# Selecting the first layer's weights: half of them by a gather from memory instead of by VectorE and GpSimd

**Profile.** How to read it: one execution, slowest core, us unless ns; L and a number is a source line. 1 busy time by engine, 2 the same in 40 slices (tenths; PEclk the granted TensorE clock), 3 DMA queues, 4 the chain that set the end, 5 groups by cost and what they waited for, 6 DMA issues and landing times.

```text
span 157.4 us, 2616 instructions; the slowest of 8 cores (156.6 to 157.4 us)
## 1 busy us (share of the span) xinstructions
PE 150.3 (95%) x830; PEld 129.4 (82%) x830; DVE 92.0 (58%) x134; ACT 73.4 (47%) x125; POOL 72.1 (46%) x64
## 2 busy tenths in 40 slices
PE   5889999999999999999999999999999999999991
PEld 4679999888888888888878888888887888888880
DVE  1789437845889938314269973151521284869881
ACT  3034793575417474039983430443423112696560
POOL 3683068648981978750089831333323040025302
PEclk9999999999999999999999999999999999999998
DMA  3949889993959994451006024010000000000113
GB/s 92 286 130 325 202 231 249 282 324 122 256 121 207 293 282 156 104 162 71 0 5 195 0 74 92 4 52 0 0 0 2 4 0 0 0 0 0 71 67 133
DMA packets 6860, 18.09 MB, mean 115 GB/s; under 512 B 1232, under 2 KB 1760, under 8 KB 6592
## 3 DMA queue, kind: packets, MB, share of 16 engines
q1 hardware_dynamic: 5008, 11.52, 25.4%
q0 software_dynamic: 1696, 6.37, 14.5%
q10 hardware_dynamic: 144, 0.04, 0.2%
HBM read 16.88 MB, written 1.05 MB: 114 GB/s over the span
## 4 chain that ended last, share of the span: by engine, by line
PE 74%; issue 6%; DMA 5%; ACT 4%; POOL 4%; DVE 3%; POOLq 1%; ACTq 0%; DVEq 0%
PE turn L928 43%; PE xp L928 21%; PE rank L928 8%; DMA w3raw<-w3t,idx 3%; DMA idt<-ids 2%; POOL w3raw L400 2%; POOL actr L417 2%; ACT w3h L605 2%; ACT bdh L493 1%; PE xp L1018 1%; PE turn L937 1%; DVE w0sel L698 1%; POOLq L101 1%; ACT actr L493 1%; DVE w0pick L350 1%
## 5 line engine op out<-in xcount | busy, mean ns | idle before, releaser
L928 PE MATMUL turn<-xth,wgh 128*128 128x512 f32 (+1 forms) x88 | 34.6, 393 | 0.0
L928 PE MATMUL turn<-xth,wgl 128*128 128x512 f32 (+1 forms) x88 | 34.5, 392 | 0.0
L928 PE MATMUL turn<-xtl,wgh 128*128 128x512 f32 (+1 forms) x88 | 34.3, 390 | 0.0
L417 POOL TENSOR_TENSOR actr<-actf,actr 128x512 fp32r<-128x512 f32 (+1 forms) x11 | 16.5, 1504 | 27.6 <-ACT actr L493 27.6
L928 PE MATMUL xp<-wdh,actr 128*128 128x512 f32 (+3 forms) x98 | 28.2, 371 | 0.4 <-POOL actr L417 0.4
L693 DVE TENSOR_TENSOR actf<-turn,sil 128x512 f32<-128x512 f32 (+1 forms) x11 | 7.6, 688 | 31.7 <-PE turn L928 30.1
L417 POOL TENSOR_TENSOR btl<-btraw,bth 128x512 fp32r<-128x512 f32 (+1 forms) x11 | 15.6, 1418 | 16.7 <-ACT bth L493 16.7
L675 DVE TENSOR_TENSOR wgl<-wgraw,wgh 128x1024 fp32r<-128x1024 f32 (+1 forms) x11 | 16.2, 1469 | 8.4 <-ACT wgh L493 8.2
L521 ACT ACTIVATE sil<-turn 128x512 f32<-128x512 f32 (+1 forms) x11 | 6.6, 596 | 29.8 <-PE turn L928 29.8
L928 PEld LDWEIGHTS xp<-wdh,actr 128*128 128x128 f32 (+1 forms) x98 | 17.3, 189 | 3.3 <-issue 0.5
L928 PEld LDWEIGHTS turn<-xtl,wgh 128*128 128x128 f32 (+1 forms) x88 | 16.3, 185 | 3.8
(11 more groups left out here) (155 smaller groups left out, 277.4 us busy)
## 6 DMA issues: line engine op xcount, KB each, us to landing
wgraw<-wgu_t SPq DMA_DIRECT2D x10, 512.0 KB
wdraw<-wd_t SPq DMA_DIRECT2D x10, 256.0 KB
xraw<-x SPq DMA_DIRECT2D x2, 512.0 KB, 6.0
out<-fo SPq DMA_DIRECT2D x3, 256.0 KB, 2.0
wgraw<-wgu_t SPq DMA_DIRECT2D x1, 384.0 KB
w0raw<-w0t SPq DMA_DIRECT2D x1, 272.0 KB, 3.5
b1raw<-b1t SPq DMA_DIRECT2D x1, 256.0 KB
a1raw<-a1t SPq DMA_DIRECT2D x1, 256.0 KB
```

The costliest lines, as they stand in the source:

```text
L417: nc.gpsimd.tensor_tensor(dst, src, f(high), ALU.subtract).then_inc(s, 1)
L928: return nc.tensor.matmul(dst, stat, mov, start=start, stop=stop, skip_group_check=True)
```

**Timings so far.**

| what | value |
|---|---|
| median of 3 runs | 159.29 us |
| the profiled execution | 159.05 us |
| its span on the slowest core | 157.4 us |
| TensorE (PE) busy | 150.3 us (95%) |
| VectorE (DVE) busy | 92.0 us (58%) |
| GpSimd (POOL) busy | 72.1 us (46%) |
| PE busy from 16 to 32 us | 15.98 of 16 us |
| pick on VectorE, group 0 and group 2 | 0.73 and 1.10 us |
| both picks on GpSimd, from 5.21 | 3.05 us |
| sum on VectorE, group 0 | 0.72 us |
| spread to `w0i`, group 0 | 0.33 us |
| gather of `aguraw`, issue to landing, median | 5.6 us |

**Computes.**

```python
x = x + L0(x)     # per sequence: W = weights[condition] (16 kinds of 32x32); einsum('bct,bcd->bdt', x, W)
x = x + L1(x)     # rank-16 adapter of 8, chosen per sequence, over 512 features
x = x + L2(x)     # gate/up/down MLP, 512 -> 1376 -> 512, with rank-16 adapters of 16, chosen per sequence
x = x + L3(x)     # per-session 32 -> 64 gelu -> 32 over channels, with masks
```

**Modification.** W0 of groups 2 and 3 is no longer picked and summed. GpSimd gathers the 32 wanted values of each partition from a new table `w0r` in memory (row = kind x 32 + channel), by an index `idx0` that VectorE computes first of all; VectorE adds the identity, column 16 of `w0raw`. Groups 0 and 1 are both picked by VectorE. The index for L2's gathers, `idx2`, is computed after the sums of groups 0 and 1, and GpSimd waits for it behind its two new gathers.

```diff
-POOL_PICK = (1, 3)
+PICKED = 2
@@ tiles
+        idx0 = sb("idx0", [P, G - PICKED], I32)
+        w0got = place("w0got", [P, G - PICKED, CH], F32)
@@ GpSimd
-            pool.wait_ge(d_w0, 16)
-            pool.wait_ge(s_chosen0, 1)
-            for g in POOL_PICK:
-                pick_w0(nc.gpsimd, g).then_inc(s_pick_pool, 1)
             pool.wait_ge(s_idx, 1)
+            for i in range(G - PICKED):
+                gather(w0got[:, i, :], w0r, idx0, i, d_w0got[i])
+            pool.wait_ge(s_idx, 2)
             pool.wait_ge(d_x[0], 16)
             for q in range(Q):
                 gather(aguraw[:, q, :], agu_t, idx2, q, d_agu[q])
@@ VectorE
+            def w0_add(g):
+                dve.wait_ge(d_w0got[g - PICKED], 16)
+                nc.vector.tensor_tensor(w0sel[:, g, :], w0got[:, g - PICKED, :], w0raw[:, :, NA0], ALU.add).then_inc(s_summed, 1)
@@
-            indices(idx2, I_C2, Q, I_P2, RK)
+            indices(idx0, I_C0 + PICKED, G - PICKED, I_P0, CH)
+            (chosen0, now for two groups, after idx0)
             dve.wait_ge(d_w0, 16)
             dve.wait_ge(s_chosen0, 1)
-            pick_w0(nc.vector, 0).then_inc(s_pick_dve, 1)
+            pick_w0(0).then_inc(s_pick, 1)
             w0_sum(0)
+            pick_w0(1).then_inc(s_pick, 1)
             w0_plus(0)
             w0_sum(1)
-            pick_w0(nc.vector, 2).then_inc(s_pick_dve, 1)
+            indices(idx2, I_C2, Q, I_P2, RK)
             w0_plus(1)
-            w0_sum(2)
-            w0_sum(3)
+            w0_add(2)
+            w0_add(3)
             w0_plus(2)
             w0_plus(3)
```

More of the change, by code:

```diff
@@ L61 @@
 I_KIND = I_CD + AS
-NI = I_KIND + NA0
+I_P0 = I_KIND + NA0
+NI = I_P0 + 1
 K_CH, K_AD, K_BLOCK, K_ROWS = 0, 1, 2, 2 + GB
@@ L83, in build_program @@
     w0t = given("w0t", [P, CH * KINDS])
+    w0r = given("w0r", [NA0 * CH, CH])
     b1t = given("b1t", [P, KH * P])
@@ L179, in build_program @@
         w0raw, w0i = place("w0raw", [P, CH, KINDS], F32), place("w0i", [P, G, P], F32)
-        chosen0, w0sel = place("chosen0", [P, G, KINDS], F32), place("w0sel", [P, G, CH], F32)
+        chosen0, w0sel = place("chosen0", [P, PICKED, KINDS], F32), place("w0sel", [P, G, CH], F32)
+        w0got = place("w0got", [P, G - PICKED, CH], F32)
         at_bt1 = nc.sbuf_base
@@ L195, in build_program @@
         adraw = at(at_act + ADRAW * 2 * NT * 4)("adraw", [P, AS, FC * AW], F32)
-        w0pick = at(at_act + ADRAW * 2 * NT * 4)("w0pick", [P, G, CH, KINDS], F32)
+        w0pick = at(at_act + ADRAW * 2 * NT * 4)("w0pick", [P, PICKED, CH, KINDS], F32)
         assert AS * FC * AW <= (ARING - ADRAW) * 2 * NT
@@ L256, in build_program @@
         d_x, d_w0 = sems("d_x", Q), sem("d_w0")
+        d_w0got = sems("d_w0got", G - PICKED)
         d_b1, d_a1 = sem("d_b1"), sem("d_a1")
@@ L265, in build_program @@
         s_chosen0, s_summed = sem("s_chosen0"), sem("s_summed")
-        s_pick_pool, s_pick_dve = sem("s_pick_pool"), sem("s_pick_dve")
+        s_pick = sem("s_pick")
         s_w0i, s_zero, s_x2f = sem("s_w0i"), sem("s_zero"), sem("s_x2f")
@@ L347, in b_arrived, with pick_w0 @@
             eng.wait_ge(d_bta if c < FIRST else d_bt0 if c < EARLY else d_bt1, 16 * Q)
-        def pick_w0(engine, g):
-            return engine.tensor_tensor(w0pick[:, g], w0raw[:], chosen0[:, g, :].unsqueeze(1).broadcast_to([P, CH, KINDS]), ALU.mult)
+        def pick_w0(g):
+            return nc.vector.tensor_tensor(w0pick[:, g], w0raw[:], chosen0[:, g, :].unsqueeze(1).broadcast_to([P, CH, KINDS]), ALU.mult)
         block = ctx.enter_context(nc.Block())
@@ L438, in _ @@
                 gather(btraw0[:, q, BA:B0], bt0_t, idx2, q, d_bt0)
-            pool.wait_ge(s_idx, 3)
+            pool.wait_ge(s_idx, 4)
             ad_gathers(0, 2)
@@ L695, in w0_sum @@
             def w0_sum(g):
-                dve.wait_ge(s_pick_pool if g in POOL_PICK else s_pick_dve, g // 2 + 1)
+                dve.wait_ge(s_pick, g + 1)
                 nc.vector.tensor_reduce(w0sel[:, g, :], w0pick[:, g], axis=mybir.AxisListType.X, op=ALU.add).then_inc(s_summed, 1)
+            def w0_add(g):
+                dve.wait_ge(d_w0got[g - PICKED], 16)
+                nc.vector.tensor_tensor(w0sel[:, g, :], w0got[:, g - PICKED, :], w0raw[:, :, NA0], ALU.add).then_inc(s_summed, 1)
             def w0_plus(g):
@@ L755, in _ @@
             dve.wait_ge(d_ids, 16)
-            nc.vector.tensor_tensor(chosen0[:, :, 0:NA0], idt[:, I_C0:I_C0 + G].unsqueeze(2).broadcast_to([P, G, NA0]),
-                                    idt[:, I_KIND:I_KIND + NA0].unsqueeze(1).broadcast_to([P, G, NA0]), ALU.is_equal).then_inc(s_chosen0, 1)
             def indices(dst, o, n, k, per):
@@ L761, in indices @@
                                                in1=idt[:, k:k + 1].broadcast_to([P, n]), op0=ALU.mult, op1=ALU.add).then_inc(s_idx, 1)
-            indices(idx2, I_C2, Q, I_P2, RK)
+            indices(idx0, I_C0 + PICKED, G - PICKED, I_P0, CH)
+            nc.vector.tensor_tensor(chosen0[:, :, 0:NA0], idt[:, I_C0:I_C0 + PICKED].unsqueeze(2).broadcast_to([P, PICKED, NA0]),
+                                    idt[:, I_KIND:I_KIND + NA0].unsqueeze(1).broadcast_to([P, PICKED, NA0]), ALU.is_equal).then_inc(s_chosen0, 1)
             dve.wait_ge(d_w0, 16)
             dve.wait_ge(s_chosen0, 1)
-            pick_w0(nc.vector, 0).then_inc(s_pick_dve, 1)
+            pick_w0(0).then_inc(s_pick, 1)
             w0_sum(0)
+            pick_w0(1).then_inc(s_pick, 1)
             w0_plus(0)
             w0_sum(1)
-            pick_w0(nc.vector, 2).then_inc(s_pick_dve, 1)
+            indices(idx2, I_C2, Q, I_P2, RK)
             w0_plus(1)
-            w0_sum(2)
-            w0_sum(3)
+            w0_add(2)
+            w0_add(3)
             w0_plus(2)
@@ L1239, in tables @@
                          .reshape(CH, CH * KINDS), (GB, 1))),
+        "w0r": c(f("L0_cond_weights").reshape(NA0 * CH, CH)),
         "b1t": c(f("L1_cond_B").reshape(NA1 * RK, KH, P).transpose(2, 1, 0).reshape(P, KH * P)),
@@ L1275, in integers @@
     ids[:, I_P3], ids[:, I_P2] = (p % CH) * 2 + (p % SIDE) // CH, p % RK
+    ids[:, I_P0] = p % CH
     consts = np.zeros((P, NK), np.float32)
```

**Estimate beforehand.** The prediction took VectorE to bound the start, between 5 and 11 us. Group 2 1.0 us later, with some 0.2 coming back, gave +0.8 to +1.0 and 160.2 us, range 159.3 to 161.3.

**After the run.** Slower: a run takes 1.3% more time than it did.

The changed kernel takes 161.73 us (median of 4 runs, 161.54 to 162.13), the kernel before 159.44 us (median of 4). The ratio is 1.0131, with a 95% interval of 1.0097 to 1.0164: slower by 2.1 us by that ratio, by 2.3 us between the two medians. The profiled execution took 162.13 us, with a span of 160.5 us. "The median core" is the median over all cores of all runs that are used, "the slowest core" the median over the runs of the slowest one.

A forecast was written before the change was run, and what follows sets the result against it.

The forecast's parts named there:

- What bounds the start: Between 5 and 11 us VectorE's picks and sums bound the kernel; a group 2 shift reaches the end almost whole.
- Removed work: At the start, VectorE loses a pick and two sums, GpSimd 3.05 us of picks; VectorE ready for group 2 near 9.5.
- The first step that failed: Waiting for the second gather puts `w0i` of group 2 at about 11.2 to 11.4, not 10.23: 1.0 us later.
- The figure of 4.2 us: Gather landing time from the last small `w3raw` gather; starting near 7.0, the second `w0got` lands near 11.2.
- The part that was to come back: Some 0.2 us returns: slack before 13.90 was not all used, and group 1 comes 0.1 earlier.
- The second step that failed: The forecast's sum of +0.8 to +1.0 us had no term for the slowest core.
- One said that the gathers land in 3 us: The 16 KB gathers land near 10, group 2 starts by 10.4, VectorE's relief counts: 159.0 us; no separate chance given.
- The other took the 5.6 us of `aguraw`: The small W0 gathers at the start take 5.6 us like those of `aguraw`: 161.5 us; no separate chance given.

**Why the prediction was right in its direction and wrong in its size.**

**Measured.** 161.73 us, ratio 1.0131 (1.0097 to 1.0164). The forecast was 160.2 us, with a range of 159.3 to 161.3: slower was right, and the size, +0.9, was less than half of what was measured (+2.1 by the ratio, +2.3 between the medians).

**The main cause** is that VectorE waits for the two gathers of W0 on the path to group 2 of the first layer. On the eight cores of the profiled run `w0i` of group 2 was written at 11.91 us (median) in place of 10.06. With both gathers kept but nobody waiting for them (fixed table columns in place of the gathered values), the ratio fell from 1.0131 to 1.0021 (0.9978 to 1.0063) and the median core from 158.7 to 156.9 us, against 157.1 before the change; four of its ten runs, left out of that ratio, took 161.83 to 162.94 us through one or two cores with a mean clock under 0.99 (160.62 us is the median of all ten), while the median core was the same. With the gathers gone and group 2 held back about as long by four more products on VectorE, the ratio was 1.015 (1.0105 to 1.0196).

**What bounds the start.** The forecast said that VectorE's work up to `w0i` bounds it, and that a shift of group 2 reaches the end almost whole. That held for a shift to later: `w0i` moved by 1.85 us at the median and the median core by 1.6 us. It does not hold the other way. With nobody waiting for the gathers `w0i` of group 2 was ready 1.35 us earlier than before the change, but TensorE began the group only 0.43 us earlier, held by its own first two groups or by the second half of x.

**Removed work.** The forecast took a pick and two sums off VectorE. It misread the pick: that of group 2 went (1.10 us), but that of group 1, which had been GpSimd's, came (0.72 us). Otherwise two sums went (1.33 us) and two adds came (0.38 us). It said that VectorE would be free for group 2 near 9.5. It was free even earlier, at 8.5 us in the median of the cores, and group 1 came 0.4 us earlier, not 0.1; with the wait gone the median core was 0.2 us under the kernel before. The work taken off VectorE, and the 3.05 us off GpSimd, was thus worth little even when it was free to act.

**The first step that failed: `w0i` of group 2 only 1.0 us later.** Measured, it was 1.85 us later. The miss has four parts. The second gather started at 7.18 us, not 7.0. The adds began at 11.56 us, not 11.2; counted as the forecast did, from the second gather, that is 4.5 us in place of 4.2 (medians of eight cores; from the first gather 5.9 us, 4.5 to 6.6). From the first add to `w0i` it took another 0.35 us, which the figure of 1.0 put at nothing. And the 10.23 us of the kernel before was that of its slowest core; its median was 10.06. The figure of 4.2 us itself, taken from a gather of `w3raw` in the middle of the kernel, was thus near, but not for its reason: that gather moved 64 KB and these 16 KB. In another execution with the same gathers and loads, with zero products added on TensorE, the adds began at 10.97 us (median), 3.9 us after the second gather, so the landing differs between executions by more than the figure missed.

**What the landing time depends on: load more than size.** The forecast argued over bytes (16 KB against 64 KB) and over the 5.6 us of the large `aguraw` gather. With the loads of `b1raw` and `a1raw` held back until the gathers had landed, the first gather took 3.4 us and the second 2.5 us from the start of its descriptors to its reader (medians of eight cores, one execution), and the adds began at 9.12 in place of 11.56 us. In the changed kernel the gathers are under way beside those loads: on core 0, between 8 and 9 us, the load queue moved 75 packets and the gather queue none, while with the loads held back the gather queue moved 37. The Trainium skill, "DMA: Bandwidth & Descriptors", section "Queues, rings and completion order", says that each DMA engine takes turns between the queues that have work for it, one packet at a time. The trace of core 0 does not show such turns before 9 us; from 9 to 10 us it has 8 packets of the gather queue beside 147 of the load queue, and what held the first ones back is not shown. The Trainium skill, "DMA: Bandwidth & Descriptors", section "Anatomy of one DMA — SWDGE (gpsimd) path", has a fixed cost of about 2.0 us for such a DMA. The 2.5 us of the second gather with the loads held back is near it; the 3.4 us of the first, and the 4.5 and 5.9 us under load, are not.

**The part that was to come back.** The forecast gave back 0.2 us for slack and an earlier group 1. Over all runs the 1.85 us of `w0i` became 1.6 us of the median core, in the two profiled executions 2.0 us, so this term is too small to be judged.

**The second step that failed: a term left out, the slowest core.** The time is that of the slowest of eight cores, and the change spread them. The slowest core lay 0.8 us above the median one before (157.9 and 157.1, 16 runs) and 1.4 us after (160.1 and 158.7, 4 runs): 1.6 us of the loss is in the median core, and 0.6 us is spread. Two things go with it. First, TensorE idled for 3.25 us ahead of group 2 on core 0 and was then granted half the clock, 1.2 GHz, so that groups 2 and 3 took 3.65 in place of 2.02 us; 8 of 32 core executions had a mean clock under 0.992, against 1 of 128 before, and in each of the four runs one of them was the slowest core or tied with it. The Trainium skill, "TensorE: Matmul & The Clock Gate", section "Part 1: The HAM clock gate (the "warmup" mystery)", describes just this throttling of an engine that has been idle. The trace agrees with its two levels. Second, the signal for which ScalarE waits ahead of the second `xth` is recorded up to 1.07 us after TensorE's last product of group 3, and up to 2.04 us where nobody waited for the gathers; ScalarE began 0.08 us after it on all these cores. Keeping TensorE busy with products of zeros made the low clock rarer (2 of 48 core executions, against 8 of 32) but left the time at 161.61 us; the clock alone is not the cause of the spread. How the 0.6 us divides between the two is not shown.

**The rivals.** One said that the gathers land in 3 us and the time is 159.0. The landing is what they do with the later loads held back, but not beside them, and the time would not have followed: with no wait at all it was 160.15 us, beside 159.49 of the kernel before. The other took the 5.6 us of `aguraw` from the second gather on and came to 161.5 us. The number is near the measured one by luck: on that path `w0i` would have come at about 12.6 us, and it came at 11.91; the rest of the loss was the slowest core. What holds of it is that bytes say little in this stretch of the kernel: the first small gather, of 16 KB, took 5.9 us, and a gather of `aguraw`, of 512 KB, had taken 5.6 us there.

**Open.** Why TensorE's signal comes late is not known: the trace does not say whether the products themselves ended late, since the ends of its matmul records are modelled, or only the signal. The delay goes with the two gathers only loosely: at most 0.99 to 2.04 us on a core in the four profiled executions with them, and 0.68, 0.37 and 0.01 us in the three without (the kernel before, the one with neither the gathers nor the wait, and the one held back on VectorE). With the gathers left out and nobody waiting, the kernel ran at 0.81 of the clock from about 30 us on, so its time does not settle it either.

**What to carry to other kernels.**

A gather in place of computation is free only behind its landing time, and this must be read under the load that it will meet: here 2.5 to 3.4 us with the 512 KB of later loads held back, and 4.5 to 5.9 us among them, for 16 KB. Bytes said little about it: a gather of 512 KB had taken 5.6 us in the same stretch. Ahead of the first matmuls, where the first loads are all in flight, picks of 0.7 to 1.1 us and two sums of 1.33 us together on VectorE, with two picks on GpSimd beside them, were the cheaper way. And where the time is that of the slowest of eight cores, add a term for the wait that is longest on any of them, and for the low clock: here it followed 3.25 us of idle TensorE on one core, and groups 2 and 3 took 1.6 us longer there.

**What the runs showed of the hardware that was not expected.**

- Of two small gathers in a row on one queue, started 1.4 us apart, the first landed only 0.2 us before the second, and its reader began 5.9 us after its start, as long as loads were in flight; with the loads held back their readers started 0.54 us apart (9.12 and 9.66, medians).
- The granted clock after an idle time is not decided by its length alone: in one execution (the kernel held back on VectorE) 2.71 us on five cores was followed by 2.02 us for the 16 matmul records on two of them and by 2.76 to 3.75 on three, and 2.35 us on another core by 3.63.
- The signal that TensorE raises with a product can be recorded up to 2.04 us after the end of its matmul record, and the engine that waits for it starts 0.08 us after the signal. Where the profile gives no releaser ("remote"), the waiting engine need not be the late one.
